# Local attention on TensorE: blocks of 64 queries and 96 keys become blocks of 32 queries and 64 keys

## The edit

Scores are formed for 32 queries and 64 keys, all 16 heads in one PSUM slot of 1024 columns, written by two pieces (`s0`, `s1`) at different places of the schedule. Maximum, subtraction, exponential and transposes then act once per tile on 1024 columns, not twice on 768. The value products take 64 rows and 32 queries; values that lie in the right rows are read where they are, the others are copied by eight DMA instead of three. The clamp of the sums of squares is a maximum over pairs (sum, 1e-24), followed by a reciprocal on VectorE and a square root on ScalarE; both norm products go to GpSimd and every exponential runs without a scale. PSUM slots go to the one that is free first by the schedule's places, and the schedule's places are new. The value and output weights are reordered by head on the host.

```diff
-            if piece in ("s0", "s1"):
-                g = int(piece[1])
...
-                for blk in range(2):
-                    for bank in range(2):
-                        half = slice(64 * bank, 64 * bank + 64)
-                        pe.matmul(p[64 * blk:64 * blk + 64, 512 * bank:512 * bank + 384], identb[half, half],
-                                  maskd[half, 1 if k % 2 or blk else 0, :], start=True, stop=False, skip_group_check=True)
-                for j in range(4):
-                    for blk in range(2):
-                        for bank in range(2):
-                            rows = slice(64 * bank, 64 * bank + 64)
-                            i = pe.matmul(p[64 * blk:64 * blk + 64, 512 * bank + 96 * j:512 * bank + 96 * j + 96],
-                                          qT[rows, 4 * g + j, 64 * blk:64 * blk + 64],
-                                          kT[rows, 4 * g + j, 64 * blk:64 * blk + 96],
+            if piece == "s0":
...
+                for blk in range(4):
+                    for bank in range(2):
+                        half = slice(64 * bank, 64 * bank + 64)
+                        pe.matmul(p[32 * blk:32 * blk + 32, 512 * bank:512 * bank + 512].rearrange("p (c k) -> p c k", c=8),
+                                  identb[half, 64 * bank:64 * bank + 32], bc(maskd[half, 1 if k % 2 or blk else 0, :], 1, 8),
+                                  start=True, stop=False, skip_group_check=True)
             if piece in ("s0", "s1"):
                 g = int(piece[1])
+                for c in range(4 * g, 4 * g + 4):
+                    for blk in range(4):
                         for bank in range(2):
+                            i = pe.matmul(p[32 * blk:32 * blk + 32, 512 * bank + 64 * c:512 * bank + 64 * c + 64],
+                                          qT[half, c, 32 * blk:32 * blk + 32], kT[half, c, 32 * blk:32 * blk + 64],
...
-                for j in range(8):
-                    for blk in range(2):
-                        half = slice(64 * blk, 64 * blk + 64)
-                        i = pe.transpose(p[0:96, 512 * blk + 64 * j:512 * blk + 64 * j + 64], P[half, 8 * g + j, :],
+                for c in range(8):
+                    for rows in range(2):
+                        half = slice(64 * rows, 64 * rows + 64)
+                        i = pe.transpose(p[:, 512 * rows + 64 * c:512 * rows + 64 * c + 64], P[half, 128 * c:128 * c + 128],
...
-                for h in range(16):
-                    for blk in range(2):
-                        i = pe.matmul(p[64 * (h % 2):64 * (h % 2) + 64, 128 * (h // 2) + 64 * blk:128 * (h // 2) + 64 * blk + 64],
-                                      v[:, blk, 64 * h:64 * h + 64],
-                                      PT[:, 8 * (h // 8) + 4 * (h % 2) + (h % 8) // 2, 64 * blk:64 * blk + 64],
-                                      start=True, stop=True, skip_group_check=True)
+                for e in range(4):
+                    for blk in range(4):
+                        for c in (2 * e, 2 * e + 1):
+                            for u in range(2):
+                                half = slice(64 * u, 64 * u + 64)
+                                if blk == (1, 3)[u]:
+                                    v = vn[half, 512 * u + 64 * c:512 * u + 64 * c + 64]
+                                else:
+                                    v = vw[half, ((0, 0, 1, 2), (0, 1, 2, 2))[u][blk], 64 * c:64 * c + 64]
+                                q0 = 512 * (blk // 2) + 64 * c + 32 * (blk % 2)
+                                i = pe.matmul(p[64 * (c % 2):64 * (c % 2) + 64, 512 * u + 128 * e + 32 * blk:512 * u + 128 * e + 32 * blk + 32],
+                                              v, pT[half, q0:q0 + 32], start=True, stop=True, skip_group_check=True)
...
+            if piece == "rt":
+                act.wait_ge(*S.ssum.at(n + 1))
+                act.activation(SS[n % 3], SS[n % 3], ACT.Sqrt).then_inc(*S.rt.up())
+            if piece == "ex":
+                P = PP[n % 3]
+                act.wait_ge(*S.sub.at(n + 1))
+                act.activation(P, P, ACT.Exp).then_inc(*S.ex.up())
...
-                dve.tensor_scalar(ss[:, 32:64], ss[:, 32:64], 1e-24, None, ALU.max).then_inc(*S.ssum.up())
+                dve.tensor_reduce(ss, SC[n % 3], AX.X, ALU.max).then_inc(*S.step_dve.up())
+                dve.wait_ge(*S.step_dve.now())
+                dve.reciprocal(ss, ss).then_inc(*S.ssum.up())
-            if piece == "nrm1":
...
-                dve.tensor_tensor(a3, a3, bc(ss[:, 16:32], 2, 64), ALU.mult).then_inc(*S.nrm_k.up())
...
-                pool.tensor_tensor(ss[:, 0:32], ss[:, 32:64], mhalf32, ALU.pow).then_inc(*S.rs.up())
...
+            if piece in ("nrm0", "nrm1"):
...
+                a3 = a1[:, 1024 * g:1024 * g + 1024].rearrange("p (h e) -> p h e", h=16)
+                pool.tensor_tensor(a3, a3, bc(ss[:, 16 * g:16 * g + 16], 2, 64), ALU.mult).then_inc(*nrm[g].up())
...
+class Slots:
+    def __init__(self, n):
+        self.last, self.until, self.place, self.prev = [None] * n, [-1e9] * n, {}, {}
+
+    def take(self, use, until):
+        i = self.until.index(min(self.until))
+        self.place[use], self.prev[use] = i, self.last[i]
+        self.last[i], self.until[i] = use, until
...
-            "o": 6646, "oT": 6735, "wo": 6903, "xxa": 7120}
+            "sum": 6578, "pn": 6759, "p": 6942, "PT": 7468, "o": 7478, "oT": 8280, "wo": 9611, "xxa": 10157}
```

More of the change, by code:

```diff
@@ L56 @@
     "kmask": ((128, 2, 128), F32),
-    "kmaskd": ((128, 2, 384), F32),
+    "kmaskd": ((128, 2, 64), F32),
     "ksel": ((128, 256), F32),
@@ L106, in before, with slot @@
         return self.uses[i] if i >= 0 else None
+class Slots:
[5 more added lines that the diff above has]
+        self.last[i], self.until[i] = use, until
+    def slot(self, use):
+        return self.place[use]
+    def before(self, use):
+        return self.prev[use]
 class Core:
@@ L694, in pool_program @@
         if first:
-            pool.memset(K.mhalf32, -0.5)
             pool.memset(mhalf, -0.5).then_inc(*S.step_pool.up())
@@ L1178, in phase_d @@
     S = C.signals(
[L1179 to L1182, removed]
+        "step_dve step_pool sh_ps q_ps k_ps qt_ps kt_ps s_ps p_ps v_ps o_ps wo_ps ft_ps fg_ps fa_ps fo_ps",
+        "xs sq_q sq_k rt qT kT ex PT vn oT fn fzT fge en",
+        "ro_q ro_k ssum sub rc xxa fone fstat fgm xxf estat xe",
+        "radd_q radd_k nrm_q nrm_k halo pn frs tab ers zeroed",
         "v0 v1 fs0 fs1 fs2 stored")
@@ L1193, in phase_d @@
     T2, SQ = sb([128, 2048]), sb([128, 2048])
-    SS = [sb([128, 64]) for _ in range(3)]
+    SS, SC = [sb([128, 32]) for _ in range(3)], [sb([128, 32, 2]) for _ in range(3)]
     QT = [sb([128, 8, 128]) for _ in range(2)]
     KT = [sb([128, 8, 160]) for _ in range(NKT)]
[L1197 to L1200, removed]
+    PP = [sb([128, 16, 64]) for _ in range(3)]
+    VN = [sb([128, 1024]) for _ in range(3)]
+    VW = [sb([128, 3, 512]) for _ in range(2)]
+    PT = [sb([128, 1024]) for _ in range(2)]
     OT = [sb([128, 8, 128]) for _ in range(2)]
@@ L1203, in phase_d @@
     FB = [(stats(C), sb([128, 2]), sb([128, 2, 128]), sb([128, 2, 128]), sb([128, 3, 256])) for _ in range(NF)]
-    TILE = {"q0": 454, "q1": 501, "sq0": 591, "ro0": 633, "sq1": 639, "ro1": 824, "ssum": 1063, "radd0": 1067,
[4 rows of a table removed]
[L1210 to L1213, removed]
+    TILE = {"q1": 999, "q0": 1401, "sq1": 1620, "ro1": 1906, "ro0": 1925, "sq0": 1965, "ssum": 2373, "radd1": 2611,
[3 rows of a table added]
+    BATCH = {"sh": 0, "xs": 598, "fd": 12837, "fst": 15069, "frs": 17286, "fn": 18737, "ft": 19075, "fzT": 19609,
+             "fg": 21308, "fge": 21908, "fa": 22304, "fgm": 22902, "fo": 26001, "xxf": 26619}
+    LAYER = {"tab": 16000, "lqk": 32099, "lv": 35625, "lwo": 40711, "lln": 49659, "lw1": 52404, "lb1": 52952, "lw2": 56201}
+    EDGE = {"e0": 28519, "e1": 29619, "e2": 31519, "e3": 31569, "out": 33919}
     order = [(1000 * (NT * l + k) + t, piece, l, k) for piece, t in TILE.items() for l in range(depth) for k in range(NT)]
@@ L1220, in phase_d @@
     order = [x[1:] for x in sorted(order)]
-    bufs = Banks(4)
-    for piece, l, k in order:
[L1224 to L1229, removed]
+    freed = {"sh": S.xs, "q0": S.ro_q, "q1": S.ro_k, "t0": S.qT, "t1": S.kT, "s0": S.sub, "p": S.PT, "v": S.vn, "o": S.oT,
+             "wo": S.xxa, "ft": S.fzT, "fg": S.fge, "fa": S.fgm, "fo": S.xxf}
+    frees = {"sh": "xs", "q0": "ro0", "q1": "ro1", "t0": "qT", "t1": "kT", "s0": "mx", "p": "PT", "v": "vn", "o": "oT",
+             "wo": "xxa", "ft": "fzT", "fg": "fge", "fa": "fgm", "fo": "xxf"}
+    bufs = Slots(4)
+    for piece, l, k in order:
+        if piece in frees and piece in TILE:
+            bufs.take((piece, l * NT + k), 1000 * (l * NT + k) + TILE[frees[piece]])
+        if piece in frees and piece in BATCH:
+            bufs.take((piece, l * NB + k), 1000 * (l * NT + 2 * k) + BATCH[frees[piece]])
     def ps(what, n):
```

(129 more changed lines are left out.)

36 lines of the change are left out of this document (7 added, 29 removed), and 5 rows, old and new, of the table TILE.

## What the kernel has to compute

```python
def l2norm(t):
    return t / jnp.maximum(jnp.linalg.norm(t, axis=-1, keepdims=True), 1e-12)
...
# local_attention: windows of w = 32 queries, each against its own and the previous 32 keys
bk2, bv2 = (look(bk), look(bv))          # [.., nw, 64, 64]
mask = (it < jb) | (it > jb + w) | (jb == -1)
sim = jnp.einsum('bhwie,bhwje->bhwij', bq, bk2) * QK_SCALE
sim = jnp.where(mask, -jnp.finfo(sim.dtype).max, sim)
attn = jax.nn.softmax(sim, -1)
out = jnp.einsum('bhwij,bhwje->bhwie', attn, bv2)
...
q = l2norm(q) * qs;  k = l2norm(k) * ksc   # then rotary tables with a scale
for i in range(DEPTH):                     # DEPTH = 6
    x = attn_layer(shift_tokens(x), Wqkv[i], q_scale[i], k_scale[i], Wo[i]) + x
    x = ffn_layer(shift_tokens(x), ...) + x
```

## The kernel as it stood

| | before |
|---|---|
| median of 3 runs | 4593.17 us (4592.66 to 4599.94) |
| profiled execution, span | 4596.8 us |
| TensorE products busy | 4085.1 us, 89% (57,664 records) |
| TensorE weight loads busy | 3035.9 us, 66% |
| VectorE busy | 3862.2 us, 84% |
| ScalarE busy | 3501.9 us, 76% |
| GpSimd busy | 3640.7 us, 79% |
| chain that ended last | TensorE 61%, VectorE 13%, GpSimd 12%, issue 8%, ScalarE 5% |

### Its profile

One profiled execution on the slowest core, in us unless ns is written; L12 is line 12 of the kernel. 1 busy time (PEld: TensorE's weight loads), 2 busy tenths in 40 slices (PEclk: granted clock), 3 DMA queues, 4 the chain that ended last, 5 costly groups with the idle time before them and its releaser, 6 DMA issues.

```text
span 4596.8 us, 140828 instructions
## 1 busy us (share of the span) xinstructions
PE 4085.1 (89%) x57664; PEld 3035.9 (66%) x57664; DVE 3862.2 (84%) x6471; ACT 3501.9 (76%) x6378; POOL 3640.7 (79%) x2624
## 2 busy tenths in 40 slices
PE   7987466557885999999999999999999999999997
PEld 5665345445663667776777767776777777777776
DVE  4664999864555989998999989998999989999994
ACT  4664788874543778887888888887888878888885
POOL 1111888863337999998999999998999999999994
PEclk9999788888997999999999999999999999999999
DMA  2000000000000222222222222222222222222222
GB/s 64 2 2 1 1 1 1 1 1 28 2 2 8 53 55 54 64 66 57 56 60 73 54 61 54 64 69 55 57 59 73 54 61 54 64 70 59 55 58 62
DMA packets 120845, 198.83 MB, mean 43 GB/s; under 512 B 66896, under 2 KB 78224, under 8 KB 120080
## 3 DMA queue, kind: packets, MB, share of 16 engines
q1 hardware_dynamic: 120208, 189.82, 16.7%
HBM read 24.12 MB, written 2.10 MB: 6 GB/s over the span
## 4 chain that ended last, share of the span: by engine, by line
PE 61%; DVE 13%; POOL 12%; issue 8%; ACT 5%; DMA 0%; DVEq 0%; POOLq 0%; SPq 0%; ACTq 0%
PE ps L1306 7%; PE ps L1250 7%; PE ps L1251 6%; PE ps L1317 6%; PE ps L1278 4%; PE ps L1297 3%; PE ps L1290 3%; PE ps L1358 3%; PE ps L1298 3%; POOL arena L1585 3%; POOL arena L1590 2%; PE ps L1347 2%; PE ps L1341 2%; PE ps L1259 2%; DVE arena L1512 2%
## 5 line engine op out<-in xcount | busy, mean ns | idle before, releaser
L1585 POOL TENSOR_TENSOR arena<-arena 128x32 f32<-128x32 f32 x192 | 1138.8, 5931 | 72.3 <-DVE arena L1498 72.3
L1590 POOL TENSOR_TENSOR arena<-arena 128x1024 f32<-128x1024 f32 x384 | 907.1, 2362 | 11.0 <-DVE arena L1489 10.9
L208 POOL TENSOR_SCALAR arena<-arena 128x2 f32<-128x2 f32 x256 | 72.5, 283 | 645.6 <-DVE arena L202 634.4
L1376 ACT ACTIVATE arena<-ps 128x1024 f32<-128x1024 f32 x384 | 391.1, 1021 | 198.3 <-PE ps L1251 193.3
L1488 DVE TENSOR_TENSOR arena<-ps,arena 128x1024 f32<-128x1024 f32 x384 | 468.5, 1220 | 79.6 <-ACT arena L1376 73.3
L1608 POOL TENSOR_TENSOR arena<-arena 128x1536 f32<-128x1536 f32 x192 | 529.0, 2755 | 1.8 <-DVE arena L1522 1.8
L1489 DVE TENSOR_TENSOR arena<-ps,arena 128x1024 f32<-128x1024 f32 x384 | 466.5, 1215 | 0.0
L1306 PEld LDWEIGHTS ps<-arena 96*64 96x64 f32 x12288 | 385.4, 138 | 115.5 <-issue 115.3
L1496 DVE TENSOR_REDUCE arena<-arena 128x32 f32<-128x2048 f32 x192 | 437.0, 2276 | 0.0
L1250 PE MATMUL ps<-arena 128*128 128x512 f32 x768 | 414.5, 622 | 18.4 <-DVE arena L1514 15.8
L1397 ACT ACTIVATE arena<-arena 128x96 f32<-128x96 f32 x1536 | 427.1, 368 | 2.4 <-DVE arena L1514 2.4
(11 more groups left out here) (252 smaller groups left out, 9793.2 us busy)
## 6 DMA issues: line engine op xcount, KB each, us to landing
arena<-arena SPq DMA_DIRECT2D x192, 384.0 KB, 4.3
arena<-arena SPq DMA_DIRECT2D x192, 256.0 KB, 3.7
arena<-arena SPq DMA_DIRECT2D x192, 128.0 KB, 2.3
arena<-in_dWqkv SPq DMA_DIRECT2D x18, 512.0 KB, 3.6
arena<-arena SPq DMA_DIRECT2D x96, 64.0 KB
arena<-arena SPq DMA_DIRECT2D x96, 63.5 KB
arena<-in_dWo SPq DMA_DIRECT2D x6, 512.0 KB, 5.8
arena<-in_x SPq DMA_DIRECT2D x4, 512.0 KB, 7.4
```

The source lines that it names most:

```text
L1585: pool.tensor_tensor(ss[:, 0:32], ss[:, 32:64], mhalf32, ALU.pow).then_inc(*S.rs.up())
L1590: pool.tensor_tensor(a1[:, half], a1[:, half], T2[:, half], ALU.add).then_inc(*radd[g].up())
```

## On the chip

New time over old: 0.9701, so faster.

The changed kernel takes 4456.45 us (median of 4 runs, 4451.68 to 4464.6) against 4594.0 us before (4 runs, 4592.66 to 4599.94). The ratio is 0.9701, with a 95% interval of 0.9689 to 0.9712: 3.0% faster, 138 us. The prediction was 4515 us, in a range of 4310 to 4760.

A forecast was written before the change was run, and what follows sets the result against it. TensorE, busy 589 of 600 us, was taken to bound the last stage. 0.4 us less per tile (77 us), some 20 us from shorter waits and some 20 us lost at the drain gave 4515 us, range 4310 to 4760.

The forecast's parts named there:

- TensorE sets the pace of the middle layers: Last stage, six layers of 32 tiles: TensorE, busy 589 of 600 us, sets the pace at about 16 us per tile.
- The price per tile: TensorE's work per tile in the last stage: 0.4 us less, a gain of 77 us in all.
- the transposes of the probabilities: TensorE, per tile: records halve from 32 to 16, time from 1.03 to about 0.52 us.
- masks and scores: TensorE, per tile: masks stay about equal at twice 0.29 us; scores take 1.4 us at about 11 ns each, 0.1 more.
- the products with the values: TensorE, per tile: 128 records at 16 ns instead of 64 at 32 ns, so 2.06 us and no change.
- No full gain from the smaller blocks: Scores and value products on TensorE: records this short may not come at the rate that columns and places suggest.
- The rival sum by columns and places: TensorE, per tile: scores fall to 0.88 us, values to 1.03; about 2 us go, 4210 us. No chance of its own given.
- The rival floor of 20.6 ns per record: TensorE scores and values take 2.64 us each, 1.4 us more per tile, about 4860 us; slower in general got 0.32.
- shorter waits: Waits on the relieved engines get shorter, giving some 20 us more.
- a longer drain: End of the last stage: the deeper schedule costs some 20 us at the drain.
- ScalarE's table loads: ScalarE, per tile: about 1.5 more loads of 1.28 us, fewer small exponentials; it should not become the limit.

## Review

### Why the prediction held its range and was too small by 60 us

**The main cause.** The kernel became faster by 138 us for two reasons. The larger one is TensorE's own work. TensorE sets the pace in the middle of the stage and has about 0.42 us less to do per tile: a layer of 32 tiles went from 516.6 to 503.0 us, which is some 81 us over 192 tiles. The other is that TensorE waits less, by 50 us over the stage. In the first 32 tiles it was idle for 54.9 us before and for 22.7 after, and behind the start of the last tile for 25.6 and 11.6. At the start GpSimd and VectorE had set the pace (busy 125 and 126 of 130 us), and the change relieved both and gave an order in which TensorE runs ahead of the norms.

**TensorE sets the pace of the middle layers: right, and shown.** The prediction read this from TensorE's 589 busy of 600 us. Where the changed kernel made its 16 transposes of the probabilities twice, it took 4548.5 us, 92 us more: 0.51 us per tile in the middle layers, the full price of the added records. Nothing hid them. It holds as long as the others stay relieved: with the old norms put back into the changed kernel a middle layer took 511.1 us, so 8 of the 13.6 us that a layer gained hang on the new norms.

**The price per tile: close, and in part by luck.** The prediction had 0.4 us less per tile. It took the transposes of the probabilities to be halved, 1.03 to 0.52 us; they came to 0.59. It took masks and scores to cost 0.1 us more; the scores came out equal (twice 0.76 before, twice 0.77 us after) and the masks fell from twice 0.18 to 0.23 us, 0.13 less (the prediction's 0.29 for a mask piece came from a view that cuts between mask and scores at another place). It took the products with the values to stay at 2.06 us; they take 2.00. These terms sum to about 0.6 us less per tile, and a layer shows 0.42. Other pieces became a little dearer in their new neighbourhood, which the prediction did not have: the products that form queries and keys went from 3.50 to some 3.68 us. The two misses offset. Over 192 tiles 0.42 us are 81 us, where the prediction had 77.

**No full gain from the smaller blocks: right.** The rival sum by columns and places gave 2 us per tile. It did not come, because a record's interval on its place of the array did not shrink with its columns. Value products of 64 columns, two side by side, followed at 32.2 ns, 64 ns for each place; with 32 columns, four side by side, at 15.6 ns, 62 ns for each place (their rows also fell, from 96 to 64). Half the columns bought nothing, and twice the places only paid for twice the records. The Trainium skill, TensorEngine Tiling (Array Packing), section Instruction Overhead, says that a matmul of one column takes as long as one of 60, and that a tiling factor should not be taken from a dimension that is already small; the trace agrees for 32 and 64 columns, with 62 and 64 ns per place, and no run here has a single column. The prediction's reason was weaker than its result: it set 32 ns for 64 columns against 20.6 ns for 96, but the first are two side by side and the second four, so that by place they are 64 and 82 ns. The rival floor of 20.6 ns per record, by which the kernel would have been slower at 4860 us, was wrong: scores followed at 12 ns.

**The start and the drain: the step that failed.** The prediction gave 20 us for shorter waits and took 20 us back for a longer drain, the time in which the stage empties. The shorter waits were worth 50 us: 32 in the first 32 tiles, 14 behind the start of the last tile and 3 between. The longer drain came as work but not as time. Behind the start of the last tile TensorE is busy for 107.3 us, where it was 97.8, and still that stretch takes 118.9 us and not 123.4, as TensorE waits less in it. With the old norms in the new order TensorE is idle for 12.0 us there, with the new work in the old order for 32.3, so these waits hang on the order and not on the norms. The prediction's stretch was the middle of the stage, where TensorE is full. In the first tiles TensorE has no feed-forward work yet, and GpSimd and VectorE, within 5% of it in the middle, become the slowest.

**Which part of the change made the start quick: two, and neither alone.** TensorE's idle time in the first 32 tiles fell from 54.9 to 22.7 us. With the old norms put back into the changed kernel, with buffers enough for the new order, the kernel took 4520.5 us and that idle time was 47.6 us, with GpSimd busy for 130.00 and VectorE for 127 of 130 us. With all of the new work in the old order the kernel took 4613.5 us and the idle time was 71.0 us; in the middle TensorE waited 62 us in 2000 for GpSimd's norm product. With the old work and the transposes one tile later it was 61.5 us. So the parts do not add up: the new norms alone, in the old order, made the kernel slower, 4805.8 us, and they are worth 64 us in the new order.

**ScalarE's table loads: right that they fill no engine.** The root and the exponential alternate, and a 1.28 us load stands before each: 2.5 loads per tile where there was one. The Trainium skill, ScalarE: Activation LUTs, section Table sets: the hidden batching unit, says that the two lie in different sets and that alternating them costs a load each; the trace agrees on the count. In the changed order ScalarE is still free for 104 of 600 us. The loads also lengthen the way of the norms through ScalarE; what that costs was not measured.

**What stays open.** The new norms in the old order cost 211 us; TensorE has three waits of 31 to 49 us in 2000 there, two of them for PSUM slots, and what sets them off was not traced. With the old norms in the new order a middle layer takes 8 us more. TensorE waits there in front of the query and key transposes, 36.6 us in 2000, and nearly all of these waits end 0.15 us after VectorE's addition that empties the slot, so it is the slot that comes late; whether VectorE is late because of its norm product was not tested. How much of the start's gain is TensorE's higher clock there (0.90 for 0.72 in the first 100 us) is open as well.

### What to carry to other kernels

Read the busy table at the start of a stage apart from its middle: where the engine that sets the pace still lacks some of its work, the next one behind it decides, and relief that is worth little in the middle pays there. Compare such stretches by idle time, as a deeper schedule moves work from the first of them to the last. A new way for a value with another latency needs its order and its buffers laid out anew: the same work lost the whole gain in the old places, and three buffers of norms in place of six made 4520 us into 5991. Before cutting matmuls into smaller blocks, price them by the interval of a record on its place, not by columns.

### What the runs showed of the hardware

Pairs of weight load and product in fp32 with 64 rows, 32 stationary columns and 64 moving columns, eight side by side, followed one another at 12 ns, 96 ns for each place (0.77 us for 64 records). By the same measure, from the start of a piece to the next, records of 64 stationary and 96 moving columns, four side by side, took 24 ns, 95 ns for each place (0.76 us for 32 records). A third fewer columns bought nothing. A GpSimd power on 128x32 elements took 5.9 us, and a product on 128x1024 took 1.9.
